# A graph network on one core: the count products' place in the messages' loop

## The chip, the core and the metric
The kernel runs on one core of a Trainium2 chip. The metric is the device time of one execution in microseconds. The core has five engines, each with its own instruction list: TensorE (PE), VectorE (DVE), ScalarE (ACT), GpSimd (POOL) and SyncE (SP). Engines wait for each other by semaphores only. SP issues plain transfers on one DMA queue (q1), POOL issues indirect gathers and scatters on another (q0); both are served by the same 16 DMA engines.

## The reference, cut to what matters
50000 nodes with 128 features, 25000 edges sorted by destination. Four layers follow each other, each `x = layernorm(x + layer(x))`. The stage in question computes the first:

```python
z = jnp.concatenate([feat[src], feat[dst], gdf_feat], axis=-1)
z = z @ W.T + b
msg = jax.nn.sigmoid(z) * jnp.where(z > 0, z, NEG_SLOPE * z)
return jax.ops.segment_sum(msg, dst, num_segments=n_nodes)
```

Beside that, the same loop finds for every edge's source node at which edge slot that node's finished row stands (so that later layers gather rows by slot). It counts, for every source, how many destinations lie below it. That count is a product on PE of a 0/1 tile with the rises of the destinations, followed by a `Tanh` with a running total on ScalarE.

## The kernel before, in words
**Tiling.** Edges lie as 128 partitions x 196 slots; a step takes J = 4 slots, so there are STEPS = 49 steps. Nodes are taken 1024 at a time (DJ = 8 rows a partition), DENSE_STEPS = 49, the last one short. Most tiles have two buffers (step even or odd), the destination rows `own4` four.

**Order.** Each engine's order is written by hand. `pipeline(eng, looped, stages, per)` (L183) takes a list of (lag, stage, count). In pass s an engine runs the stages in the order of the list, each for step s - lag. `edges` and `nodes` fill in the count. The first four passes and the last ones are unrolled, those between run in a loop of two or four passes. A function `wait_done` waits until a step's signal is up; `wait_free` waits until the step two before has given its buffer back.

**The messages' loop (layer "msg", with the nodes of "nodes1" beside it).** In pass s, before the change:
- POOL (`gather_ends`, L784, all steps unrolled): four gathers of source rows (L748), after `tr_b` of step s - 2, and four of destination rows (L756), after `pre` of step s - 4.
- PE (L969): `messages(s-1)` (L943, twelve products into `ps[3]`), `transpose_ends(s)` (L931, waits for the gathered rows, transposes at L910 and L940), `probe(0)(s)` and `probe(1)(s)` (L955, L963 and L964: the count products of two slots each, all into the one bank `ps[2][1]`). A probe waits for the comparison's signal `probe` and for the half of ScalarE's count ahead of it (`dact`).
- ScalarE (L1241): `silu_messages(s-1)` (L1221), `copy_ends(s)` (L1207, L1216), `count_past(0)(s)` (L1232, L1234), `new_nodes(s-1)` (eight rows, L1198), `count_past(1)(s)`, `new_x1(s-2)` (four rows, L1198). `count_past(0)` waits for `found` of step s - 2.
- VectorE (L1660): `past_blocks(s)` (L1611, the comparison at L1614, which waits for the source row and for both probes of step s - 2), `message_sums(s-1)` (L1597 and four running sums at L1573, which raise `accd`), `x1_sums(s-1)`, `keep_found(s-1)`, `node1_moments(s)`, `inverse_roots(s)` (eleven small steps, L1643 to L1648), `x1_shifts(s-1)`, `node1_shifts(s)` (L1537).
- SP (L604): `load_src_row(s)` (L590), `load_ea(s)` (L600, L601), `load_nodes(s)` (L564, waits for the node rows `n_row` of step s - 2), `dump(s-2)` (L552, waits for `accd` of step s - 2), `store(s-3)` (L556, waits for ScalarE's `newd` of step s - 3), `zero_sums(s-1)` (L579), `store_nodes(s-2)` (L571).

An instruction list is strict: whatever waits holds up all that stands behind it on its engine.

Of the kernel before, what the change touches and what calls it, by code (L numbers as in the profile page):

```python
# [37 lines left out]
STEPS = T // J  # L38
DJ = 8
DENSE_FULL = N_NODES // (P * DJ)  # L40
# [43 lines left out]
def step(s):  # L84
    return Step(s // 2, s % 2, s % 4, s // 4)
# [46 lines left out]
def wait_done(eng, signal, g):  # L132

    eng.wait_ge(signal.sem, signal.per * g.index() + (signal.base + signal.per))


def wait_part(eng, signal, g, part):

    eng.wait_ge(signal.sem, signal.per * g.index() + (signal.base + part))


def wait_free(eng, signal, g):


    if not g.first_use():
        eng.wait_ge(signal.sem, signal.per * g.index() + (signal.base - signal.per))
    elif signal.base:
        eng.wait_ge(signal.sem, signal.base)
# [34 lines left out]
def pipeline(eng, looped, stages, per=2):  # L183


    longest = max(lag for lag, _, _ in stages)

    def at(s):
        for lag, stage, count in stages:
            if 0 <= s - lag < count:  # L190
                stage(step(s - lag))

    first = (longest + 3) // 2 * 2 if per == 2 else (longest + 5) // 4 * 4
    loops = (looped - first) // per
    for s in range(first):
        at(s)
    with eng.Fori(0, loops) as i:
        for h in range(per):
            for lag, stage, _ in stages:
                t = first + h - lag  # L200
                stage(Step(i * (per // 2) + t // 2, t % 2, t % 4, i + t // 4))
    for s in range(first + per * loops, max(lag + count for lag, _, count in stages)):
        at(s)
# [11 lines left out]
def edges(*stages):  # L215

    return [(lag, stage, STEPS) for lag, stage in stages]
# [7 lines left out]
def nodes(lag, stage):  # L225

    return (lag, stage, DENSE_STEPS)


def gnn_program(nc, x, src, dst, edge_attr, w0, b0, w_gat, att, w1l, b1, w1r, w2l, b2, w2r,  # L230
# [9 lines left out]
    with ctx:  # L240
# [210 lines left out]
        for layer, use in LAYERS.items():  # L451
            flow[layer] = {}
            steps = use.get("steps", STEPS)
            for kind, total in (("front", steps), ("back", steps + 1)):
                for n in use.get(kind, []):
                    if n not in sems:
                        sems[n], counts[n] = sem(n), 0
                    per = use.get("per", PER).get(n, 1)
# [45 lines left out]
        def one_of(ap, g, j):  # L504

            return ap[:, bass.ds(g.index() * J + j, 1)]
# [3 lines left out]
        def _(sp):  # L510
# [132 lines left out]
            def store_y(g):  # L643
                wait_done(sp, D["y"], g)
                for lo, hi in parts(g):
                    sp.dma_start(node_rows(y_nodes, 0, g)[lo:hi], node_y[lo:hi, g.b, :, :]).then_inc(D["n_y"].sems[g.b], 16)

            _, store = dump_and_store(L, x2_table)
            pipeline(sp, DENSE_FULL, [nodes(5, store_h1), nodes(5, store_y), nodes(3, store_nodes(D, x2_table, SLOTS))]
                     + edges((3, store), (0, load_own(L, L["pre"], x1_table, own_rows, L["own"]))) + [nodes(0, load_x1_sums)])  # L650
# [227 lines left out]
        def _(pe):  # L878
# [42 lines left out]
            def carry(L, width, used, steps=STEPS, last=acc[:, LAST_B, J - 1, :]):  # L921

                pe.wait_ge(L["accd"].sem, L["accd"].at(steps))
                pe.wait_ge(used.sem, used.at(steps))
                te.matmul(ps[0][0][:, 0:width], sum_carry[:, :], last[:, 0:width],
                          start=True, stop=True).then_inc(carried, 1)
# [28 lines left out]
            def probe(h):  # L955

                def make(g):
                    wait_done(pe, L["probe"], g)
                    wait_part(pe, L["dact"], g, h)
                    for i in range(2):  # L960
                        out_c, t = slice(i * (T + 1), (i + 1) * (T + 1)), 2 * h + i
                        lhs = past[:, g.b, t * P:(t + 1) * P]
                        te.matmul(ps[2][1][:, out_c], lhs, rise_hi[:, :], start=True, stop=False)  # L963
                        last = te.matmul(ps[2][1][:, out_c], lhs, rise_lo[:, :], start=False, stop=True)  # L964
                    last.then_inc(L["dpe"].sem, 1)
                return make

            pe.wait_ge(rises_made, 1)
            pipeline(pe, STEPS, edges((1, messages), (0, transpose_ends), (0, probe(0)), (0, probe(1))), per=4)  # L969
            carry(L, F, L["cp_a"])  # L970
            pe.wait_ge(L["cp_b"].sem, L["cp_b"].at(STEPS))
            open_rows(L, 2, None)
# [45 lines left out]
            def nodes_transpose_x2(g):  # L1018
                pn = dense_p(g)
                wait_done(pe, D["n_row"], g)  # L1020
                wait_previous(pe, D["x2tc"], g)
                for j, bank, _, c in by_bank(pn):
                    last = te.transpose(ps[0][bank][:, c], node_out[0:pn, g.b, j, :], ident[0:pn, 0:pn])  # L1023
                last.then_inc(D["x2tp"].sem, 1)
# [149 lines left out]
        def _(act):  # L1174
# [12 lines left out]
            def normed_rows(L, k, rows, to, made, out_ring=None, used=(), root_of=None):  # L1187

                def make(g, jn=None):
                    pn, jn = dense_p(g) if k == "n" else P, jn or (J if k == "e" else DJ)  # L1190
                    root = root_of(g) if root_of else NORM[k][1][:, g.b, :]
                    if out_ring:
                        wait_drained(act, L[out_ring], g)
                    for signal in used:
                        wait_free(act, L[signal], g)
                    wait_done(act, L[f"{k}_nm"], g)
                    for j in range(jn):
                        last = sc.activation(to[0:pn, g.b, j, :], rows[0:pn, g.b, j, 0:F], ACT.Identity,  # L1198
                                             bias=NORM[k][2][0:pn, g.b, j:j + 1], scale=root[0:pn, j:j + 1])
                    last.then_inc(L[made].sem, 1)  # L1200
                return make
# [22 lines left out]
            def count_past(h):  # L1224

                def make(g):
                    if h == 0:
                        wait_free(act, L["found"], g)
                    wait_part(act, L["dpe"], g, h + 1)
                    for i in range(2):  # L1230
                        j, at = 2 * h + i, i * (T + 1)
                        sc.activation(gaps[:, g.b, j, 0:T], ps[2][1][:, at:at + T], ACT.Tanh, bias=one_of(srcb, g, j), scale=-STEEP,  # L1232
                                      accum_out=hit4[:, g.b, j:j + 1])
                    sc.activation(hit4[:, g.b, J + 2 * h:J + 2 * h + 2], ps[2][1][:, T:2 * T + 2:T + 1], ACT.Copy).then_inc(L["dact"].sem, 1)  # L1234
                return make
# [2 lines left out]
            act.wait_ge(index_made, 1)  # L1238
            new_x1 = normed_rows(L, "e", pre, new_rows, "newd", "stored", root_of=lambda g: both_root[:, 1 - g.b, 0:J])
            new_nodes = normed_rows(D, "n", node_in, node_out, "n_row", "n_out", root_of=lambda g: both_root[:, g.b, J:J + DJ])  # L1240
            pipeline(act, DENSE_FULL, edges((1, silu_messages), (0, copy_ends), (0, count_past(0))) + [nodes(1, new_nodes)] + edges((0, count_past(1)), (2, new_x1)))  # L1241
            new_x1(FIX, 1)


# [171 lines left out]
        def _(dve):  # L1416
# [165 lines left out]
            def fix_sums(L, width, times, to=acc[:, FIX.b, 0, :], tiles=J):  # L1582

                n = LAYER_NO[next(k for k in flow if flow[k] is L)]
                dve.wait_ge(fix_in, 16 * (n + 1))
                dve.wait_ge(fix_own_in, FIX_OWN_AT[n])
                dve.wait_ge(carried, times)
                v.tensor_tensor(to[:, 0:width], fix_acc[:, 0:width], ps[0][0][:, 0:width], ALU.add)\
                    .then_inc(L["accd"].sem, tiles)
# [65 lines left out]
            def node1_shifts(g):  # L1655
# [1 line left out]
                shift_of(D, "n", g, pn, DJ, both_root[0:pn, g.b, J:J + DJ])  # L1657

            v.memset(both_root[:, :, :], 1.0)
            pipeline(dve, DENSE_FULL, edges((0, past_blocks), (1, message_sums), (1, x1_sums), (1, keep_found)) + [nodes(0, node1_moments)]  # L1660
                     + [(0, inverse_roots, STEPS + 1)] + edges((1, x1_shifts)) + [nodes(0, node1_shifts)], per=4)
            fix_sums(L, F, 1)
            x1_sums(FIX, 1)
            inverse_roots(Step((STEPS + 1) // 2, (STEPS + 1) % 2), 1)
# [410 lines left out]
```

## Time and profile before

| what | value |
|---|---|
| median of 3 runs | 3061.14 us (3060.12 to 3069.88) |
| profiled execution, its own time | 3061.62 us |
| span of the profiled execution | 3059.9 us |
| busy over the span | PE 59%, DVE 73%, ACT 66%, POOL 62% |
| granted TensorE clock, mean | 0.766 |
| the messages' loop | about 45 to 550 us of the span |

The busy shares are means over stages that have different limits. The reader should therefore look at the stage's own window, ask which engine has no idle time that another engine ends, and then follow one step through the instruction lists.

### The profile page before, as it was taken

To read this page: it belongs to the slowest core of one execution; us is meant where nothing else is said; L and a number is where in the kernel's file an instruction comes from. 1 tells how busy PE (TensorE), PEld (TensorE's weight loads), DVE (VectorE), ACT (ScalarE), POOL (GpSimd) and SP (SyncE) were. 2 spreads that over 40 slices of the span, in tenths; PEclk is the share of its full clock that TensorE was granted. 3 is DMA by queue.
4 is the path that set the end of the run, shared out by engine and by line. 5 is a ranking of instruction groups with operands and counts; after the bars stand their busy time and mean duration, and the time that the engine had idled before them with its cause. 6 is when DMAs were issued, how large, how long until landed. Compare 5 with 4: busy or idle time off the path is not lost.

```text
span 3059.9 us, 52239 instructions
## 1 busy us (share of the span) xinstructions
PE 1814.5 (59%) x9371; PEld 1349.2 (44%) x9371; DVE 2248.2 (73%) x8475; ACT 2021.5 (66%) x5238; POOL 1897.2 (62%) x1803
## 2 busy tenths in 40 slices
PE   3666666354454542777777676757775666445552
PEld 3655555233333331555555333326654555333331
DVE  6788788866666663888777566657887988888883
ACT  3888888544434442788787688874555888578874
POOL 5777777588888886333333455537775766136665
PEclk9777777677767766899889788888997888755555
DMA  4889888333333334899999799977886888544441
GB/s 146 288 297 297 290 299 293 111 63 62 62 62 62 62 62 80 297 349 345 332 340 337 264 323 325 326 271 224 256 263 220 293 292 290 180 144 136 145 145 49
DMA packets 293490, 663.84 MB, mean 217 GB/s; under 512 B 55198, under 2 KB 88617, under 8 KB 293425
## 3 DMA queue, kind: packets, MB, share of 16 engines
q1 hardware_dynamic: 214609, 549.74, 51.8%
q0 software_dynamic: 78816, 113.45, 16.3%
q14 instruction: 51, 0.42, 0.0%
q8 instruction: 14, 0.23, 0.0%
HBM read 342.83 MB, written 324.08 MB: 218 GB/s over the span
## 4 chain that ended last, share of the span: by engine, by line
DVE 16%; ACT 11%; PE 10%; issue 10%; DMA 10%; DVEq 2%; POOL 1%; SPq 1%; ACTq 0%; POOLq 0%
ACT node_out L1198 7%; DMA node_in<-y_nodes 4%; DVE n_stats L1520 4%; PE ps L1030 3%; DMA node_in<-x_table 2%; DMA acc_dump<-acc 2%; PE ps L1041 2%; DVE acc L1573 2%; PE ps L1163 1%; ACT node_x2t L1198 1%; PE ps L1023 1%; DVE node_in L1937 1%; DVE node_in L1824 1%; DVE e_stats L1520 1%; PE ps L1151 1%
## 5 line engine op out<-in xcount | busy, mean ns | idle before, releaser
L1198 ACT ACTIVATE node_out<-node_in,n_shift,n_root 128x128 f32<-128x128 f32 (+1 forms) x1176 | 468.2, 482 | 75.0 <-DVE n_shift L1537 74.7
L748 POOL DMA_INDIRECT sums<-gat_sums,dst_safe_i x196 | 185.2, 945 | 297.6 <-DVE pre L1824 236.0
L813 POOL DMA_INDIRECT gat_sums<-sums,add_idx x196 | 320.2, 1634 | 66.5 <-issue 58.8
L1520 DVE BATCH_NORM_STATS2 n_stats<-node_in 128x6 f32<-128x256 f32 (+1 forms) x784 | 279.2, 419 | 81.8 <-DMA node_in<-y_nodes 70.7
L866 POOL DMA_INDIRECT out_dram<-node_x2t,out_index x196 | 212.6, 1085 | 202.6 <-ACT node_x2t L1198 138.6
L756 POOL DMA_INDIRECT src_rows<-x_table,row_i x200 | 202.1, 1010 | 132.8 <-issue 54.1
L756 POOL DMA_INDIRECT sums<-x_table,row_i x192 | 192.1, 1000 | 99.1 <-issue 50.6
L748 POOL DMA_INDIRECT src_rows<-in_x_dram,src_i x196 | 192.0, 980 | 78.5 <-issue 57.6
L748 POOL DMA_INDIRECT own_rows<-x_table,row_i x196 | 191.9, 979 | 65.8 <-issue 57.9
L756 POOL DMA_INDIRECT own_rows<-in_x_dram,dst_safe_i x196 | 193.2, 986 | 59.8 <-issue 58.5
L1207 ACT ACTIVATE t_a<-ps 128x512 f32<-128x512 f32 (+1 forms) x198 | 116.3, 588 | 159.6 <-PE ps L910 159.5
L988 PE MATMUL ps<-node_h,msg 128*128 128x512 f32 (+1 forms) x200 | 110.4, 728 | 146.1 <-DVE node_h L1754 146.1
L988 PE MATMUL ps<-node_y,msg 128*128 128x512 f32 (+1 forms) x192 | 104.9, 721 | 153.3 <-DVE node_y L1754 153.3
L1198 ACT ACTIVATE new_rows<-pre,e_shift,e_root 128x128 f32<-128x128 f32 x393 | 161.3, 484 | 10.7 <-DMA x_table<-new_rows 8.4
L1207 ACT ACTIVATE t_b<-ps 128x512 f32<-128x512 f32 (+1 forms) x198 | 116.0, 586 | 71.1 <-PE ps L910 71.1
L910 PE MATMUL ps<-ident,own_rows 128*128 128x128 f32 x588 | 102.9, 304 | 97.4 <-DMA own_rows<-in_x_dram,dst_safe_i 92.1
L1198 ACT ACTIVATE node_out<-node_in,n_shift,both_root 128x128 f32<-128x128 f32 (+1 forms) x392 | 156.2, 495 | 0.3 <-DVE n_shift L1537 0.3
L910 PE MATMUL ps<-ident,msg 128*128 128x128 f32 x590 | 108.0, 312 | 71.7 <-DVE msg L1870 61.1
L1151 PE MATMUL ps<-ident,node_out 128*128 128x128 f32 x197 | 49.5, 428 | 165.6 <-ACT node_out L1198 139.8
L988 PEld LDWEIGHTS ps<-node_h,msg 128*128 128x128 f32 x200 | 60.3, 316 | 195.0 <-issue 171.2
L988 PEld LDWEIGHTS ps<-node_y,msg 128*128 128x128 f32 x192 | 57.1, 312 | 199.7 <-issue 186.8
L1777 DVE TENSOR_TENSOR add_idx<-key,dummy_rows 128x4 int32<-128x4 f32 x49 | 8.0, 163 | 185.3 <-DMA gat_sums<-sums,add_idx 185.1
(355 smaller groups left out, 6597.8 us busy)
## 6 DMA issues: line engine op xcount, KB each, us to landing
x_table<-node_out SPq DMA_DIRECT2D x144, 512.0 KB
own_rows<-x_table SPq DMA_DIRECT2D x245, 256.0 KB, 3.0
node_in<-x_table SPq DMA_DIRECT2D x96, 512.0 KB
acc_dump<-acc SPq DMA_DIRECT2D x147, 264.0 KB
x_table<-new_rows SPq DMA_DIRECT2D x147, 256.0 KB
gat_sums<-node_x2t SPq DMA_DIRECT2D x49, 528.0 KB, 6.3
node_sums<-gat_sums SPq DMA_DIRECT2D x48, 528.0 KB
node_in<-in_x_dram SPq DMA_DIRECT2D x48, 512.0 KB
```

What stands on the lines that cost most here:

```text
L748: g_.indirect_dma_start(out=to[:, g.b, j, 0:width], out_offset=None, in_=tab, in_offset=bass.IndirectOffsetOnAxis(ap=indices(j), axis=0)). ...
L756: g_.indirect_dma_start(out=to4[g.q][:, j, 0:F], out_offset=None, in_=tab, in_offset=bass.IndirectOffsetOnAxis(ap=indices(j), axis=0)).the ...
L813: g_.indirect_dma_start(out=gat_sums[:, :], out_offset=bass.IndirectOffsetOnAxis(ap=add_idx[:, g.b, j:j + 1], axis=0), in_=sums[:, g.b, j, ...
L866: g_.indirect_dma_start(out=out[:, :], out_offset=bass.IndirectOffsetOnAxis(ap=out_index[:, t:t + 1], axis=0), in_=wide_new[:, g.b, j, :], ...
L910: last = te.transpose(ps[bank][g.b][:, j * F:(j + 1) * F], tiles[:, j, 0:F], ident[:, :])
L988: te.matmul(ps[2][g.b][:, 0:n], msg[:, g.b, j, 0:F], same[g.b][:, j, 0:n], start=j == J - 1, stop=j == 0)
L1030: last = te.matmul(ps[1][h][:, :], w1r_t[:, :], node_x2t[:, g.b, h * J * F:(h + 1) * J * F], start=True, stop=True)
L1041: last = te.matmul(ps[3][bank][0:pn, i * F:(i + 1) * F], node_h1t[:, g.b, j * F:j * F + pn], w2r_t[:, :], start=False, stop=i == J - 1)
L1151: last = te.transpose(ps[g.b][j // J][:, j % J * F:(j % J + 1) * F], node_out[:, g.b, j, :], ident[:, :])
L1198: last = sc.activation(to[0:pn, g.b, j, :], rows[0:pn, g.b, j, 0:F], ACT.Identity, bias=NORM[k][2][0:pn, g.b, j:j + 1], scale=root[0:pn, j ...
L1207: sc.activation(to[:, g.b, 0:jn * F], ps[bank][g.b][:, 0:jn * F], ACT.Copy).then_inc(L[copied].sem, 1)
L1520: last = v.bn_stats(NORM[k][0][0:pn, g.b, j:j + 2, :].rearrange("p j c -> p (j c)"), rows[0:pn, g.b, j:j + 2, 0:F].rearrange("p j f -> p f ...
```

## The change
PE's first count product is put at the head of a pass; ScalarE's first count too, its second count ahead of the node rows; on VectorE the lags of all stages but the comparison grow by one, so that the comparison runs one step further ahead of the rest. SP's and POOL's lists stay.

```diff
@@ tensor
-            pipeline(pe, STEPS, edges((1, messages), (0, transpose_ends), (0, probe(0)), (0, probe(1))), per=4)
+            pipeline(pe, STEPS, edges((0, probe(0)), (1, messages), (0, transpose_ends), (0, probe(1))), per=4)
@@ scalar
-            pipeline(act, DENSE_FULL, edges((1, silu_messages), (0, copy_ends), (0, count_past(0))) + [nodes(1, new_nodes)] + edges((0, count_past(1)), (2, new_x1)))
+            pipeline(act, DENSE_FULL, edges((0, count_past(0)), (1, silu_messages), (0, copy_ends), (0, count_past(1)))
+                     + [nodes(1, new_nodes)] + edges((2, new_x1)))
@@ vector
-            pipeline(dve, DENSE_FULL, edges((0, past_blocks), (1, message_sums), (1, x1_sums), (1, keep_found)) + [nodes(0, node1_moments)]
-                     + [(0, inverse_roots, STEPS + 1)] + edges((1, x1_shifts)) + [nodes(0, node1_shifts)], per=4)
+            pipeline(dve, DENSE_FULL, edges((0, past_blocks), (2, message_sums), (2, x1_sums), (2, keep_found)) + [nodes(1, node1_moments)]
+                     + [(1, inverse_roots, STEPS + 1)] + edges((2, x1_shifts)) + [nodes(1, node1_shifts)], per=4)
```

## Rows read from the trace of the kernel before

**Rows 1.** Window 71 to 535 us: busy time by engine; POOL's groups by line
```profile
71.00:535.00 464.00, 303.50 (x1983) 271.94 (x1984) 376.10 (x1353) 381.18 (x1169) 353.36 (x359) 0.77 0.90 295
...
L756 POOL DMA_INDIRECT own_rows<-in_x_dram,dst_safe_i x180 | 178.0, 989 | 54.9 <-issue 53.7 <-PE ps L910 1.2
L748 POOL DMA_INDIRECT src_rows<-in_x_dram,src_i x178 | 174.5, 980 | 54.3 <-issue 52.7 <-PE ps L910 1.5
```

**Rows 2.** Timeline of DVE at 71 us: start, length in us, engine, line
```profile
71.06 0.47 DVE L1614 TENSOR_SCALAR same_bf<-node_h,block_from 128x512 bf16<-128x512 f32 x1
```

**Rows 3.** Timeline of DVE, 525 to 535 us, one whole pass
```profile
525.10 0.48 DVE L1614 TENSOR_SCALAR same_bf<-node_h,block_from 128x512 bf16<-128x512 f32 x1
...
526.41 1.81 DVE L1573 SCALAR_TENSOR_TENSOR acc<-acc,keep,msg 128x128 f32<-128x128 f32 x4 [0.23 <-DVE msg L1597]
...
534.71 0.16 DVE L1537 SCALAR_TENSOR_TENSOR n_shift<-n_stats,both_root 128x8 f32<-128x8 f32 x1
534.89 0.49 DVE L1614 TENSOR_SCALAR same_bf<-node_h,block_from 128x512 bf16<-128x512 f32 x1
```

**Rows 4.** Waits, us in total, times, longest: PE 71:535, then SP 60:540
```profile
PE ps L963 <- ACT hit L1234: 58.3, 45, 2.0
...
SPq L552 <- DVE acc L1573: 1.4, 1, 1.4
```

**Rows 5.** Timeline at 536 us: four running sums and the dump behind
```profile
536.13 1.52 DVE L1573 SCALAR_TENSOR_TENSOR acc<-acc,keep,msg 128x128 f32<-128x128 f32 x4
...
537.67 0.33 SPq L552 DMA_DIRECT2D acc_dump<-acc  x1
```

**Rows 6.** Timeline of SP's issues, 305 to 321 us
```profile
310.26 0.33 SPq L571 DMA_DIRECT2D x_table<-node_out  x1
310.84 0.90 SPq L590 DMA_DIRECT2D node_h<-src_line  x1
...
315.07 0.36 SPq L564 DMA_DIRECT2D node_in<-in_x_dram  x1
315.71 0.38 SPq L552 DMA_DIRECT2D acc_dump<-acc  x1
317.46 0.35 SPq L556 DMA_DIRECT2D x_table<-new_rows  x1
318.07 0.33 SPq L579 DMA_DIRECT2D gat_sums<-node_x2t  x1
318.66 0.33 SPq L571 DMA_DIRECT2D x_table<-node_out  x1
319.58 0.53 SPq L590 DMA_DIRECT2D node_h<-src_line  x1
```

**Rows 7.** Landing of L579's zeros, 71:535; issues by size, 100:520
```profile
DMA to landing us min/median/max: 5.0/6.3/7.0
...
gat_sums<-node_x2t SPq DMA_DIRECT2D x41, 528.0 KB, 6.3
...
x_table<-node_out SPq DMA_DIRECT2D x41, 512.0 KB
...
node_h<-src_line SPq DMA_DIRECT2D x41, 256.0 KB
```

**Rows 8.** Timeline of DVE: the comparison that follows the load of 310.84
```profile
318.83 0.48 DVE L1614 TENSOR_SCALAR same_bf<-node_h,block_from 128x512 bf16<-128x512 f32 x1
```

**Rows 9.** Timeline of ACT, 308 to 318 us
```profile
311.70 3.19 ACT L1198 ACTIVATE node_out<-node_in,n_shift,both_root 128x128 f32<-128x128 f32 x8
314.78 0.43 ACT L1232 ACTIVATE node_sums<-ps,srcb 128x196 f32<-128x196 f32 x1
...
315.63 1.67 ACT L1198 ACTIVATE new_rows<-pre,e_shift,both_root 128x128 f32<-128x128 f32 x4
```

**Rows 10.** Timelines of POOL and DVE at the stage's end
```profile
531.31 0.94 POOL L756 DMA_INDIRECT own_rows<-in_x_dram,dst_safe_i  x1 [0.30 <-issue]
...
543.76 0.69 DVE L1597 SCALAR_TENSOR_TENSOR msg<-gate 128x512 f32<-128x512 f32 x1
```

## Prediction

> **What bounds the kernel now.** I read the table of windows first, then POOL's groups by line, then the waits of each engine, and last the timeline of single steps. The stage that the change touches is the messages' loop: 49 steps, each with one pass of the bodies of PE, ScalarE (ACT), VectorE (DVE) and SyncE (SP) and eight indirect gathers by GpSimd (POOL). Its steady part runs from the product comparison `past_blocks(3)` at 71.06 us to `past_blocks(48)` at 534.89 us [rows 2, 3], so a step takes 463.83 / 45 = 10.31 us. In this window no compute engine is full (ACT 381 of 464 us, DVE 376, PE 304) [rows 1]. POOL is: a gather takes 989 or 980 ns, and before each lies an idle gap that ends by "issue", 53.7 us over about 176 of them, 0.30 us each. Eight times 0.985 + 0.305 is 10.32 us, the step itself. Only 1.2 and 1.5 us of POOL's idle time in 464 us was ended by PE [rows 1]. So POOL sets the pace, and the others wait for its rows. PE's largest wait that this change aims at, the first count product waiting for the hits of ScalarE's second count, is 58.3 us over 45 steps, 1.3 us each [rows 4]; it lies beside POOL's time and is worth nothing while POOL paces.
>
> **The change part by part.** No instruction is added or removed; the program order of three engines changes.
>
> PE: `probe(0)` moves from behind `transpose_ends` to ahead of `messages`. Its wait for the hits is then served while the previous step's transposes are copied. Worth at most the 1.3 us a step just read, and hidden. ScalarE: `count_past(0)` moves ahead of `silu_messages`, `count_past(1)` ahead of `new_nodes`. The node rows then follow 0.85 us later (a count takes 315.63 - 314.78 us) [rows 9]; ScalarE has 464 - 381 = 83 us of room in 45 steps, 1.8 us each, so this is hidden too.
>
> VectorE: this is the part that matters. All lags but that of `past_blocks` grow by one, so the order among the others stays, but `past_blocks(i)` now stands ahead of `message_sums(i-2)`, where it stood ahead of `message_sums(i-1)`. VectorE must now have the source row of step i before it may start the sums of i-2. SP's list is not touched. In its pass i it issues the source row(i), edge rows(i), node rows(i), dump(i-2), store(i-3), zeros(i-1), node store(i-2). The source row(i) stands therefore behind dump(i-3), and dump(i-3) waits for the running sums of i-3. Before, those sums lay in the pass that begins with `past_blocks(i-2)`; now they lie in the pass that begins with `past_blocks(i-1)`. This closes a ring of ONE step: past(i-1), message sums(i-3), dump(i-3), three more stores, load of the source row(i), past(i). Before, the same ring ran over two steps and had twice the time. Queued behind the waiting comparison are all of VectorE's sums, moments, Newton steps and shifts, and ScalarE's rows and SP's stores wait for those.
>
> Cost of a turn of the ring:
> - From the start of the comparison to the end of the four running sums: 526.41 + 1.81 - 525.10 = 3.12 us [rows 3].
> - From there to the dump's issue: the sums that end at 537.65 release the dump at 537.67, 0.02 us [rows 5].
> - SP's issues from the dump to the source row. Dump to store is 1.75 us in the trace, but there the store follows ScalarE's rows; the nearest step without a wait is node load to dump, 0.64, and I take 0.65. Store to zeros 0.61, zeros to node store 0.59, node store to source row 0.58 in one pass and 0.92 in the next, 0.75 on average. Together 2.60 us [rows 6].
> - The landing of the source row. The trace gives no landing time for it, so I bound it. The zeros are issued 1.51 us ahead of the source row in one pass (318.07 to 319.58) and 0.59 + 0.58 = 1.17 us in the other, and land 6.3 us (median) after their issue [rows 6, 7]; the source row is in the same queue behind them and behind 512 KB of node rows, so from its own issue it should take at least 6.3 - 1.17 = 5.1 us. From above: issued at 310.84, it was used at 318.83 [rows 6, 8], so at most 8.0 us. I take 6.8, a little above the middle, since 512 + 256 KB stand or move behind the zeros [rows 7].
> - Landing to comparison: 0.05 us, an estimate like the 0.02 above.
>
> Sum 3.12 + 0.02 + 2.60 + 6.8 + 0.05 = **12.6 us a step** against 10.31. Bounds: 10.9 with a landing of 5.1, 13.8 with 8.0.
>
> On the landing the trace and a rule stand like this: the zeros, 528 KB, need 6.3 us, and nearly all of the stage runs with the DMA engines 90% busy [rows 1, 7]. The Trainium skill (DMA: Bandwidth & Descriptors, Queues, rings and completion order) says that an engine takes descriptors in the order of its ring, and that the increment of a semaphore lands only after every earlier write of that DMA engine. By that rule the small load of the source row inherits the time of the four stores ahead of it.
>
> A second ring, of two steps, runs through ScalarE: from a comparison through VectorE's whole pass 534.71 + 0.16 - 525.10 = 9.77 us [rows 3], 0.05 to ScalarE, node rows 3.08 and new rows 1.67 us [rows 9], 317.46 - 317.30 = 0.16 to the store's issue [rows 6, 9], 0.61 + 0.59 + 0.75 = 1.95 us of issues, the landing, 0.05. That is 16.7 + 6.8 = 23.5 us for two steps, 11.75 a step: shorter than the first ring, which thus decides. VectorE's pass alone, 9.79 us, fits into both. POOL would issue its gathers ahead, stop at PE's `tr_b`, and be idle for some 2.3 us a step.
>
> Over the stage: 45 steps x (12.6 - 10.31) = 103 us. At the end `past(48)` stands three VectorE passes ahead of the end in place of two: one more pass, 9.8 us, before `message_sums(48)`, which now starts at 543.76 [rows 3, 10]. The start I leave as it is (both begin with rows that land before VectorE is free). What follows the stage waits for all of it, so nothing later hides this. 103 + 10 = 113 us. The profiled execution took 3061.62 us (span 3059.9), the median is 3061.14: the sum gives **3174 us**, 3.7% slower.
>
> **The rivals.**
> (a) *The queue empties first.* With a slower step the DMA engines are less than 90% busy, and the load could land in 3.9 to 5.1 us (the shortest landing of the zeros, 5.0, less 1.17 is 3.8 [rows 7]). Then the longer ring lies between 10.3 and 10.9 us a step and the time is 3071 to 3099. Against it: the four stores ahead of it, of which zeros and node rows alone are 1.04 MB [rows 7], are issued in the same 2.6 us in any case.
> (b) *Hidden.* If the load lands within 3.9 us, the two rings take at most 9.7 and (16.7 + 3.9) / 2 = 10.3 us, and POOL's 10.31 is the longest again: 3062, give or take 3. For it: the source row is only 256 KB. The Trainium skill (same page, Anatomy of one DMA) fits one transfer of the gpsimd path by 2.0 us plus its bytes at 436 GB/s, which would be an estimated 2.6 us for it. Against it: the 6.3 us of the zeros [rows 7].
> (c) *Faster.* If (b) holds and the new order spreads the load on memory, POOL's gathers could fall from 985 ns to the shortest, 940 (the last gather's 0.94) [rows 1, 10]: 8 x 0.045 x 49 = 18 us, 3044 us. It decides only if the landing is under about 3.2 us ((16.7 + 3.2) / 2 = 9.95, eight gathers of 1.245), and PE's saved wait would bring nothing beside it.
> (d) *SP slower.* If dump to store keeps its 1.75 us in place of 0.65 because the stores of ScalarE's rows come later, the ring is 13.7 us and the time 45 x 3.4 + 10 = 163 us more, 3225.
>
> **How the numbers follow.** Forecast (ring of one step, landing 5.1 to 8.0 us): 0.79. (a) 0.08, (b) 0.05, (c) 0.03, (d) 0.05. The ends of the forecast are 45 x 0.6 + 10 = 37 us (3099) and 45 x 3.5 + 10 = 167 us (3229). The range that should hold 8 in 10 is 3120 to 3215 (rings of 11.4 to 13.5 us); it leaves out (b), (c), (d), most of (a) and the outer ends. A measurement of this kernel can tell about 0.3%, 9 us, from no change. Faster by more: (c), 0.03. Within: (b), 0.05. Slower by more: the rest, 0.92.
>
> **What would show it.** In the profile after: the distance of two comparisons (L1614) grows to about 12.6 us; DVE's waits get a new first place, the comparison with a releaser "issue" or a DMA, over 2 us a step; SP's dump is released by DVE's running sums in nearly every step, where it was in 1 of 46 before [rows 4]; POOL's gathers get a wait on PE's transposes of some 2 us a step; PE's wait for the hits is gone or becomes one for the comparison; DMA share in the stage falls from 0.90 to about 0.90 x 10.31 / 12.6 = 0.74. The stages behind keep their lengths. I would be wrong in mechanism if POOL stayed without waits for PE, or if the dump was still issued right behind the node load; wrong in size if the landing left 5.1 to 8.0 us.

## The result and the profile after

The changed kernel takes 3151.27 us (median of 8 runs, 3137.88 to 3164.97) against 3064.14 us (8 runs) of the kernel before: ratio 1.0282, 95% interval 1.0257 to 1.0308. The forecast was 3174 us with a range of 3120 to 3215. The profiled execution took 3150.08 us, its span is 3148.4, 88.5 us longer than the span before.

The table of windows of the changed kernel, over the steady part of the stage (columns: the window and its length, busy time and count of PE, PE's weight loads, DVE, ACT, POOL, the granted clock, the DMA engines' busy share, GB/s), and POOL's groups by line in the same window:

```profile
72.00:613.00 541.00, 309.67 (x1980) 296.72 (x1980) 372.05 (x1350) 380.26 (x1163) 354.08 (x360) 0.78 0.76 253
```

```profile
L756 POOL DMA_INDIRECT own_rows<-in_x_dram,dst_safe_i x180 | 180.8, 1005 | 54.9 <-issue 54.6 <-PE ps L910 0.3
L748 POOL DMA_INDIRECT src_rows<-in_x_dram,src_i x179 | 173.1, 967 | 127.6 <-PE ps L910 78.8 <-issue 48.7
```

Nearly the same work (POOL busy 354 us, ACT 380, DVE 372, against 353, 381 and 376 in [rows 1]) now fills 541 us in place of 464. POOL has lost its place as the pace: 78.8 us of its idle time before the source gathers are ended by PE's transposes, where it was 1.5 us. The DMA engines are less busy, 0.76 against 0.90.

The waits of DVE, SP, PE and ACT in that stage (us in total, times, longest):

```profile
DVE same_bf L1615 <- DMA node_h<-src_line: 110.7, 46, 7.1
```

```profile
SPq L564 <- ACT node_out L1198: 180.6, 44, 4.6
SPq L552 <- DVE acc L1574: 75.6, 45, 5.7
```

```profile
PE ps L963 <- DVE same_bf L1615: 233.2, 45, 8.8
PE ps L963 <- ACT hit L1234: 2.6, 2, 1.4
```

```profile
ACT node_sums L1232 <- DVE found_at L1619: 128.1, 44, 6.4
```

The comparison (one line lower now, L1615) waits for the source row's DMA in all 46 steps, 2.4 us each. SP's dump waits for the running sums in 45 steps, where it was 1 [rows 4]. PE's wait for the hits is down from 58.3 to 2.6 us, but PE now waits 233 us for the comparison in the same place. The 128 us of ScalarE are waits for VectorE's `keep_found`, which stands behind the comparison in the same pass.

Two turns of the ring, SP's timeline first (start, length in us), then VectorE's:

```profile
387.81 0.38 SPq L552 DMA_DIRECT2D acc_dump<-acc  x1
...
390.50 0.35 SPq L590 DMA_DIRECT2D node_h<-src_line  x1
...
399.31 0.38 SPq L552 DMA_DIRECT2D acc_dump<-acc  x1
399.97 0.36 SPq L556 DMA_DIRECT2D x_table<-new_rows  x1
400.61 0.33 SPq L579 DMA_DIRECT2D gat_sums<-node_x2t  x1
401.14 0.58 SPq L571 DMA_DIRECT2D x_table<-node_out  x1
401.97 0.86 SPq L590 DMA_DIRECT2D node_h<-src_line  x1
```

```profile
395.99 0.49 DVE L1615 TENSOR_SCALAR same_bf<-node_h,block_from 128x512 bf16<-128x512 f32 x1 [1.78 <-DMA node_h<-src_line]
396.39 0.69 DVE L1598 SCALAR_TENSOR_TENSOR msg<-gate 128x512 f32<-128x512 f32 x1
397.31 1.82 DVE L1574 SCALAR_TENSOR_TENSOR acc<-acc,keep,msg 128x128 f32<-128x128 f32 x4 [0.24 <-DVE msg L1598]
...
405.41 0.17 DVE L1538 SCALAR_TENSOR_TENSOR n_shift<-n_stats,both_root 128x8 f32<-128x8 f32 x1
408.82 0.49 DVE L1615 TENSOR_SCALAR same_bf<-node_h,block_from 128x512 bf16<-128x512 f32 x1 [3.24 <-DMA node_h<-src_line]
```

Read round: comparison at 395.99, sums done at 399.13, dump 399.31, store, zeros, node store, source row 401.97, next comparison 408.82. VectorE is done with its pass at 405.58 and stands idle for 3.24 us. The turn before has nearly the same time from dump to load (2.69 us, here 2.66) and a shorter landing (390.50 to 395.99).

The ends of the stage, comparison of step 3, comparison of step 48 and the last message sums, from VectorE's timeline:

```profile
72.42 0.54 DVE L1615 TENSOR_SCALAR same_bf<-node_h,block_from 128x512 bf16<-128x512 f32 x1 [7.07 <-DMA node_h<-src_line]
...
613.48 0.49 DVE L1615 TENSOR_SCALAR same_bf<-node_h,block_from 128x512 bf16<-128x512 f32 x1 [2.35 <-DMA node_h<-src_line]
...
630.59 0.68 DVE L1598 SCALAR_TENSOR_TENSOR msg<-gate 128x512 f32<-128x512 f32 x1
```

A step is (613.48 - 72.42) / 45 = 12.02 us against 10.31. The stage begins 1.4 us later (72.42 against 71.06, [rows 2]), its 45 steps take 77.2 us more, and from `past(48)` to the last sums it is 17.1 us against 8.9 [rows 3, 10], 8.2 more. Together 86.8 of the 88.5 us; what follows the stage is 1.7 us longer than before, less than one kernel's runs differ by.

### The profile page after: what moved, and what is told of

Read it like the earlier page. It is cut to its first block, busy times and chain, and to the rows that moved or that the text cites. A ratio compares the mean times of both kernels' runs of the same rounds, so it can differ in the third digit from the quotient of the medians.

```text
span 3148.4 us, 52261 instructions
## 1 busy us (share of the span) xinstructions
PE 1807.5 (57%) x9371; PEld 1364.8 (43%) x9371; DVE 2243.9 (71%) x8475; ACT 2021.9 (64%) x5238; POOL 1895.2 (60%) x1803
## 4 chain that ended last, share of the span: by engine, by line
DVE 16%; ACT 11%; DMA 11%; issue 9%; PE 8%; DVEq 1%; POOL 1%; SPq 1%; ACTq 0%; POOLq 0%
ACT node_out L1198 7%; DMA node_in<-y_nodes 4%; DVE n_stats L1521 4%; DMA acc_dump<-acc 3%; DMA node_in<-x_table 3%; PE ps L1030 2%; PE ps L1163 2%; DVE acc L1574 1%; DVE node_in L1825 1%; PE ps L1041 1%; ACT node_x2t L1198 1%; DVE node_in L1938 1%; PE ps L1151 1%; DVE e_stats L1521 1%; DVE msg L1713 1%
## 5 line engine op out<-in xcount | busy, mean ns | idle before, releaser
L963 PE MATMUL ps<-rise_hi,same_bf 128*128 128x197 bf16 x196 | 49.6, 286 | 244.2 <-DVE same_bf L1615 239.1
L1232 ACT ACTIVATE node_sums<-ps,srcb 128x196 f32<-128x196 f32 x196 | 81.1, 423 | 155.8 <-DVE found_at L1619 130.1
```

## Experiments

Theory: a ring of one step (comparison, running sums, dump, three issues, landing of the source row) made by VectorE's longer lead. Main rival: the new order of PE and ScalarE costs the time. Each ratio is against runs of the kernel before that were shared by its group.

**VectorE's part alone**

```diff
 tensor, scalar: as before
-            pipeline(dve, ... (0, past_blocks), (1, message_sums), (1, x1_sums), ...
+            pipeline(dve, ... (0, past_blocks), (2, message_sums), (2, x1_sums), ...
```

> VectorE's part of the change alone: lags of all its stages but the comparison one longer; PE and ScalarE keep their order of before. Theory (ring of one step: comparison, running sums, dump, three more issues of SP, landing of the source row, next comparison; 12.0 us a step as measured in the changed kernel against 10.31): neither PE nor ScalarE is in the ring, so the step stays 12.0 us and the time 3150 us, give or take 10. Rival (the 12.0 us come from the new order of PE and ScalarE, where PE's first product waits at the head of a pass and ScalarE's first count waits for found): without that order the step is 10.3 us again and the time 3064.

Measured: 3150.64 us, ratio 1.0270 (1.0245 to 1.0296), a step of 12.16 us. The whole loss is there without any change on PE or ScalarE. The rival falls.

**PE's and ScalarE's part alone**

```diff
-            pipeline(pe, STEPS, edges((1, messages), (0, transpose_ends), (0, probe(0)), ...
+            pipeline(pe, STEPS, edges((0, probe(0)), (1, messages), (0, transpose_ends), ...
-            pipeline(act, ... (1, silu_messages), (0, copy_ends), (0, count_past(0)) ...
+            pipeline(act, ... (0, count_past(0)), (1, silu_messages), (0, copy_ends), ...
 vector: as before
```

> PE's and ScalarE's part alone, VectorE as before. Theory: the comparison of step s is then released only at the end of VectorE's previous pass, and the message sums behind it wait for silu, which now stands behind PE's first product and twelve products of messages. A step is comparison 0.5, product 0.7, messages 2.7 (at full clock) to 4.4, silu 0.6 and the rest of VectorE's pass 9.4, that is 14 to 15.6 us in place of 10.3: 45 x 3.7 to 5.3 us more, 3230 to 3305 us. Rival (PE's and ScalarE's order is what costs the 88 us of the change): 3150. Third (the order is hidden behind GpSimd): 3064.

Measured: 3342.14 us, ratio 1.0911 (1.0887 to 1.0935), above the expected 3230 to 3305. Here is why VectorE got its longer lead: without it, the message sums stand behind silu, which stands behind PE's twelve products, which stand behind the comparison that VectorE has just finished. VectorE's timeline, then PE's, in this kernel:

```profile
323.37 0.49 DVE L1615 TENSOR_SCALAR same_bf<-node_h,block_from 128x512 bf16<-128x512 f32 x1
...
329.26 0.69 DVE L1598 SCALAR_TENSOR_TENSOR msg<-gate 128x512 f32<-128x512 f32 x1 [5.40 <-ACT gate L1221]
...
338.49 0.48 DVE L1615 TENSOR_SCALAR same_bf<-node_h,block_from 128x512 bf16<-128x512 f32 x1
```

```profile
339.11 0.35 PE L963 MATMUL ps<-rise_hi,same_bf 128*128 128x197 bf16 x1 [8.87 <-DVE same_bf L1615]
...
339.75 0.68 PE L950 MATMUL ps<-w0s_t,t_a 128*128 128x128 f32 x2
...
344.25 0.39 PE L952 MATMUL ps<-w0e_t,t_e 65*128 65x128 f32 x2
```

The short turn is 5.89 us from comparison to message sums and 9.23 for the rest, 15.12 us, inside the expectation of 14 to 15.6. But a step is 16.25 us on the mean (comparisons of steps 3 to 48), outside it. Most of the miss is in the term of PE: in three of four turns the twelve products take longer than in the short one, as from 338.49, where they run 339.75 to 344.64, 4.9 us where I had 4.4 at most, with 0.62 from comparison to PE's start that I had left out. The rest of the pass is mostly 9.2 to 9.9 us, where I had 9.4.

**The source row's load one step further ahead too**

```diff
-            pipeline(sp, DENSE_FULL, edges((0, load_src_row), (0, load_ea)) + [nodes(0, load_nodes(...))] + edges((2, dump), (3, store))
-                     + [nodes(1, zero_sums), nodes(2, store_nodes(...))])
+            pipeline(sp, DENSE_FULL, edges((0, load_src_row), (1, load_ea)) + [nodes(1, load_nodes(...))] + edges((3, dump), (4, store))
+                     + [nodes(2, zero_sums), nodes(3, store_nodes(...))])
```

> The changed kernel, and on SP the source row's load runs one step further ahead too (all other lags of SP's list one longer). Theory: the ring of one step over the dump becomes one of two steps (12.0 / 2 = 6 us a step), the ring over ScalarE one of three (about 23 / 3), so GpSimd's 10.31 us a step is the longest again. Time 3064 us, give or take 10. Rival (the cost lies in PE's and ScalarE's order, or in VectorE's longer lead itself): stays at 3150.

Measured: 3065.13 us, ratio 1.0005 (0.9991 to 1.0019). One lag on SP takes the whole loss away. In its window 75 to 500 us POOL is the pace again:

```profile
L756 POOL DMA_INDIRECT own_rows<-in_x_dram,dst_safe_i x168 | 166.6, 991 | 51.2 <-issue 49.4 <-PE ps L910 1.8
L748 POOL DMA_INDIRECT src_rows<-in_x_dram,src_i x164 | 158.1, 964 | 50.0 <-issue 49.1 <-PE ps L910 0.9
```

The landing of the source row is not shorter here (7.0 us on the mean, in the landing records of its semaphores); it is only issued early enough.

**The dump one step later**

```diff
-            ... + edges((2, dump), (3, store))
+            ... + edges((3, dump), (3, store))
```

> The changed kernel with the dump on SP one step later (lag 3 in place of 2), the source row's load where it is. Theory: the dump no longer ties the source row to the sums of the same pass. What is left is the ring of two steps over VectorE's whole pass (9.8 us), ScalarE's node and new rows (4.75), SP's issues (2.1) and the landing (5.95 in the changed kernel): 22.8 / 2 = 11.4 us a step, 45 x 1.1 + 8 = 57 us above the kernel before, 3121 us (3100 to 3135). If the ring of two steps is not there: 3064. If the dump is not what ties the ring: 3150.

Measured: 3139.59 us, ratio 1.0241 (1.0218 to 1.0263), a little above the expected band of 3100 to 3135, clearly below 3150 and far from 3064. The dump was what made the ring one step long. In this kernel it no longer waits for the sums; SP waits for ScalarE alone (75 to 535 us):

```profile
SPq L564 <- ACT node_out L1198: 185.2, 39, 8.1
SPq L556 <- ACT new_rows L1198: 12.0, 39, 0.7
```

Behind the ring of one step the ring of two steps over ScalarE is there, at 11.77 us a step. The prediction had 11.75 for this ring with a landing of 6.8; the expectation was low because it took the 5.95 of the changed kernel, and in this kernel the landing is 6.7. VectorE's timeline shows the two-step beat, a long and a short gap by turns:

```profile
284.17 0.49 DVE L1615 TENSOR_SCALAR same_bf<-node_h,block_from 128x512 bf16<-128x512 f32 x1 [3.97 <-DMA node_h<-src_line]
...
293.98 0.49 DVE L1615 TENSOR_SCALAR same_bf<-node_h,block_from 128x512 bf16<-128x512 f32 x1 [0.17 <-DMA node_h<-src_line]
...
307.56 0.49 DVE L1615 TENSOR_SCALAR same_bf<-node_h,block_from 128x512 bf16<-128x512 f32 x1 [3.79 <-DMA node_h<-src_line]
```

**The source row's load right behind the dump**

```diff
+            pipeline(sp, DENSE_FULL, edges((1, load_ea)) + [nodes(1, load_nodes(...))] + edges((3, dump), (0, load_src_row), (4, store))
+                     + [nodes(2, zero_sums), nodes(3, store_nodes(...))])
```

> The changed kernel with the source row's load moved on SP to the place right behind the dump, ahead of store, zeros and node store. The ring of one step stays whole, only two of its terms shrink: the issues of SP from 2.5 to 0.65 us and the landing, which has 1.3 MB less ahead of it. Theory (the landing is the time of what stands ahead in the queue): landing 4 us or less, ring 3.3 + 0.65 + 4 + 0.15 = 8.1 us, ring of two steps about 9, so GpSimd's 10.3 us decides again: 3064, give or take 10. Rival (the landing is 6 us whatever stands ahead of it): ring of one step 10.1, ring of two steps (9.8 + 3.1 + 0.8 + 6 + 0.15) / 2 = 9.9, time the same 3064, but then VectorE waits for the row's DMA in most steps and SP's dump comes late; by the first theory that wait is nearly gone.

Measured: 3063.35 us, ratio 0.9998 (0.9983 to 1.0013): the time is what both theories said. The landing, 4.85 us on the mean, lies between them, and so does the wait in its window 75 to 530 us:

```profile
DVE same_bf L1615 <- DMA node_h<-src_line: 13.6, 16, 2.1
```

The ring of one step still closes over the dump in SP's list; with its two terms smaller it fits under POOL's time, and the dump waits for the sums six times only, 2.2 us in total (75 to 520 us).

**Two other places in SP's list.** Node load between store and zeros:

```diff
+            pipeline(sp, DENSE_FULL, edges((0, load_src_row), (0, load_ea), (2, dump), (3, store)) + [nodes(0, load_nodes(...))]
+                     + [nodes(1, zero_sums), nodes(2, store_nodes(...))])
```

> The changed kernel with the node rows' load moved on SP from ahead of the dump to between store and zeros: one issue more and 512 KB more between the dump and the source row's load. Theory (ring of one step with these terms): the issue costs 0.6 us; the landing should go from 5.95 us to the 6.65 us that r4_dump_later had with the node load close ahead. Ring 12.0 + 0.6 + 0.7 = 13.3 us, 45 x 1.3 = 58 us above the changed kernel: 3209 us. If the landing goes by bytes at the queue's 240 GB/s: 2.1 us more, ring 14.7, 3272. If SP's order ahead of the load doesn't count at all: 3150.

Zeros ahead of the node load:

```diff
+            pipeline(sp, DENSE_FULL, edges((0, load_src_row), (0, load_ea)) + [nodes(1, zero_sums), nodes(0, load_nodes(...))]
+                     + edges((2, dump), (3, store)) + [nodes(2, store_nodes(...))])
```

> The changed kernel with the zeros' store moved on SP from behind the dump to ahead of the node rows' load: one issue and 528 KB less between the dump and the source row's load, the same bytes a step. Theory: issue 0.6 us less, landing some 0.6 us less (half of what r5_src_behind_dump saved with 1.3 MB, 1.15 us), ring 10.8 us, 45 x 1.2 = 54 us below the changed kernel: 3096 us. By bytes at 240 GB/s the landing falls by 2.2 us, the ring is 9.2 and GpSimd paces: 3064. If the order doesn't count: 3150.

Measured: 3217.64 us, ratio 1.0490 (1.0446 to 1.0534), and 3104.64 us, ratio 1.0125 (1.0084 to 1.0166). Nothing but the order of SP's issues moved the time by 66 us up and 47 us down, both 9 us above the expectation: the landing was put at 6.65 and 5.35 us and is 7.00 and 5.72. The terms of the ring, means over the turns of steps 4 to 47 (the landing from the records of the source row's semaphore, the rest from the starts of the instructions):

| kernel | comparison to dump | dump to load | landing | release | step |
|---|---|---|---|---|---|
| changed kernel | 3.34 | 2.61 | 5.93 | 0.14 | 12.02 |
| VectorE's part alone | 3.32 | 2.58 | 6.15 | 0.14 | 12.16 |
| node load in the burst | 3.36 | 3.10 | 7.00 | 0.14 | 13.61 |
| zeros early | 3.36 | 1.99 | 5.72 | 0.14 | 11.21 |

The terms add up to the step within 0.03 us. That alone is bookkeeping, as they follow each other without a gap. What shows the ring is that its links are waited for: the comparison waits for the source row's DMA in 46, 46, 46 and 45 of 46 steps, and the dump for the sums in 45, 45, 45 and 39.

**POOL relieved.** In the kernel before, the four gathers of destination rows became one plain transfer of as many bytes. It reads consecutive rows, so these two kernels leave out the choice of rows by destination and don't compute the layer:

```diff
-                gather4(L, g, lambda j: at_tile(dst_safe_i, g, j), x[:, :], own4, "pre")
+                if g.index() >= 4:
+                    pool.wait_ge(L["pre"].sem, L["pre"].at(g.index() - 3))
+                g_.dma_start(own4[g.q][:, :, 0:F], x[0:SLOTS, :].rearrange(...)[:, g.index() * J:(g.index() + 1) * J, :])
```

> The kernel before, with the four gathers of destination rows of a step replaced by one plain DMA of as many bytes on the same engine (rows of consecutive nodes are read in place of the edges' destinations). GpSimd's time a step falls from 10.3 to about 6.5 us. Theory (GpSimd paces the stage, VectorE's pass of 9.8 us is next): a step of 9.8 to 9.9 us, 45 x 0.45 = 20 us less, 3043 (3035 to 3052). Rival (something else paces at 10.3 us, such as the DMA engines at 90% busy or PE's and ScalarE's alternation): 3064.

The same relief in the kernel with the source row's load ahead:

> r3_src_ahead (all three parts of the change, source row's load one step further ahead) with the same relief of GpSimd as r7_before_relieved (consecutive rows in place of the destinations'). It asks what the new order of PE and ScalarE is worth once GpSimd doesn't cover it. Theory (VectorE's pass of 9.8 us is the next bound and covers it as well): the same as r7_before_relieved within 0.3%, 3043. Rival (PE's 1.3 us a step come out): lower than r7_before_relieved by 15 us or more.

Measured: 3036.82 us, ratio 0.9902 (0.9874 to 0.9931), and 3034.30 us, ratio 0.9902 (0.9872 to 0.9931); a step of 9.71 us in both. POOL did pace the stage, and VectorE's pass is the next bound. That the DMA engines paced it is unlikely: they are busy 0.95 with 314 GB/s in the window 75 to 500 us, where it was 0.90 with 295 [rows 1], though one plain transfer may cost them less than four gathers. The new order of PE and ScalarE still brings nothing once POOL doesn't cover it; VectorE's pass, which now decides, covers it as well. In the first of the two kernels, window 75 to 500 us, POOL's line shows the pace gone:

```profile
L748 POOL DMA_INDIRECT src_rows<-in_x_dram,src_i x172 | 175.6, 1021 | 218.4 <-PE ps L913 174.4 <-issue 44.0
```

**VectorE and SP without PE and ScalarE**

```diff
 tensor, scalar: as before
 vector: as changed
 sync: as in the kernel with the source row's load ahead
```

> VectorE's part of the change and the source row's load one step further ahead on SP, PE and ScalarE as before: the kernel of r3_src_ahead without the new order of PE and ScalarE. Theory (that order is hidden behind GpSimd): the same time as r3_src_ahead within 0.3%, 3065, with PE's wait for the hits of the second count back at some 55 us in the stage. Rival (the order gives part of its 1.3 us a step): slower than r3_src_ahead by 10 to 55 us.

Measured: 3061.51 us, ratio 0.9984 (0.9968 to 1.0000), against 1.0005 with the new order. The two intervals overlap and no version beats the kernel before by what can be measured. PE's wait for the hits in this kernel (window 75 to 530) and in the one with the new order (75 to 520):

```profile
PE ps L963 <- ACT hit L1234: 56.6, 45, 1.6
```

```profile
PE ps L963 <- ACT hit L1234: 56.1, 44, 1.9
```

The wait that the new order was to shorten is as long with it as without it while POOL paces: PE's first product at the head of a pass waits for the same second count, only from another place. It is shorter where PE is held by the comparison first. In the changed kernel that leaves 2.6 us of it. With POOL relieved, 75 to 500 us, it is 14.9 us with the new order against 50.6 without, but the wait for the comparison grows from 77.9 to 125.5 us.

## Why the prediction was right, and where its size was off

The direction and the mechanism held. Point by point:

- *POOL paces, with 10.31 us a step.* Shown: relieving POOL took the step to 9.71 us, and in the changed kernel POOL waits for PE.
- *PE's and ScalarE's moves are hidden.* As far as the time goes, shown under POOL (1.0005 against 0.9984) and with POOL relieved (0.9902 both). The step "PE's wait is served while the transposes are copied, worth up to 1.3 us" was wrong in itself: the wait stays at 56 us where the comparison doesn't hide it. The forecast that it would be gone from the changed kernel's profile came true for the other reason that it named, PE waiting for the comparison.
- *VectorE's longer lead closes a ring of one step over dump(i-3).* Shown three ways: that part alone costs all of it, moving the dump by one step breaks that ring, and moving the source row's load ahead takes the loss away.
- *The terms.* Comparison to dump was put at 3.12 + 0.02 and measured 3.34: the sums release the dump after 0.18 us in the rows above (399.13 to 399.31), where the row of before had 0.02. SP's issues were put at 2.60 and measured 2.61; so the dump-to-store step of 1.75 us was indeed a wait for ScalarE's rows. The release was put at 0.05 and is 0.14. **The landing was the term that was mis-sized**: taken as 6.8, measured 5.93. The ring was put at 12.59 us and is 12.02, 0.57 less: the landing takes 0.87 off, sums (0.20), release (0.09) and issues (0.01) give 0.30 back. 45 x 0.57 = 26 us, with 1.4 more at the start and 1.6 less at the end, makes the distance between the 113 us of the forecast and the measured 87.
- *Why the landing was too long.* 6.8 us was close to the kernel before, where the landing records have 6.85. It went wrong in being carried over to a kernel where the node load is issued 2.3 us ahead of the dump on the mean (1.64 in the turn above) in place of 0.6. The nearest thing to a test is the kernel with the dump one step later: it differs in the dump's place alone, has the node load 0.6 us ahead of it again, and its landing is back at 6.7. With the node load in the burst it is 7.0. Rival (a), the queue that empties at a slower step, had the direction but not the reason: the table in the last section shows no tie to the DMA engines' busy share.
- *The bounds of the landing* rested on a row that shows half of the turns. The 6.3 us of [rows 7] are zeros of one of their two semaphores, 6.1 us on the mean over 23 turns; the landing records of the other have 4.4 us over 20 turns. So 5.1 us was not a floor, and in the changed kernel single turns landed after 4.7 us. The weight that the 6.3 us had against rivals (a) and (b) was too great; that their landings didn't come was in part luck.
- *The end of the stage.* One more pass was put at 9.8 us and cost 8.2. The passes there are unrolled and shorter than those of the loop, which the rows of before had already: 534.89 to 543.76 is 8.87 us with its comparison [rows 3, 10]. The row of the loop was the wrong one to take; why unrolled passes are shorter was not tried. The start cost 1.4 us that I had left at nothing.
- *The ring of two steps* was put at 11.75 us and is 11.77 where it decides.
- *Ring order and the semaphore's increment.* What the Trainium skill (DMA: Bandwidth & Descriptors, Queues, rings and completion order) says of them spoke for a landing well above that of a lone 256 KB load, and the trace agrees: in all 46 turns of the changed kernel the source row landed at least 1.0 us behind the node store that is issued just ahead of it. It took 5.9 us, where the load of step 2, issued at 46.12 us with nothing ahead of it on SP's queue for 15 us, landed after 3.3 us.
- *The estimate of 2.6 us* from the Trainium skill's fit (same page, Anatomy of one DMA), which is for the gpsimd path, would have hidden everything. The runs speak against it for this load: in the steady part of the stage none landed in under 4.0 us in any kernel.

## What to carry to other kernels

When one engine's stage is moved ahead of its neighbours, write down what that stage waits for, who issues it, and behind which of its own results the issue stands in that engine's list: a lead of one step on one engine with the load left in place turns a ring of two steps into one of one. The price is then one sum, the ring against the present pace, and not the wait that the move was made for. If a consumer gets a lead, give its load the same lead.

## What the runs showed of the hardware

The landing of this 256 KB load behind other transfers of the same queue follows neither the bytes ahead of it nor the mean busy share of the DMA engines. All the kernels below move the same transfers in a step. The first and third columns are means over the turns, the second is the share over the stage from the comparison of step 3 to that of step 48:

| kernel | node load ahead of the dump | DMA engines busy | landing |
|---|---|---|---|
| kernel before | 0.6 | 0.90 | 6.85 |
| source row ahead | 0.6 | 0.88 | 7.0 |
| dump one step later | 0.6 | 0.78 | 6.7 |
| PE's and ScalarE's part alone | 0.6 | 0.57 | 6.6 |
| node load in the burst | behind the dump | 0.69 | 7.00 |
| VectorE's part alone | 2.4 | 0.76 | 6.15 |
| changed kernel | 2.3 | 0.76 | 5.93 |
| zeros early | 1.4 | 0.81 | 5.72 |

With the 512 KB node load close ahead of the burst, or in it, the landing is 6.6 to 7.0 us at shares of 0.57 to 0.90. With the node load over 2 us ahead it is 5.9 to 6.2. Taking 528 KB of stores to DRAM (the zeros) out of the burst shortened it by 0.2 us only (5.93 to 5.72), though at the stage's 253 GB/s 528 KB would be 2.1 us. In that kernel the node load also came closer, so the price of the zeros alone is not shown. Moving store, zeros and node store away together left 4.85 us, against 6.7 us with all of them there and the node load likewise close ahead. Why a load ahead of it would weigh more than the stores was not tried.
